# Between a recurrence and the last stage: scales spread by TensorE, the last tile's sums in two parts, the last stage's constants prepared in that tile

## The diff under test

- The last tile's loop is written out on GpSimd and ScalarE. SyncE loads the constants for `finish` (weights, rows, spread matrix, norm weights) in that tile, into storage that `k_scale`, `v_scale` and `squares` no longer need. From step 8 of the tile on GpSimd makes the bf16 parts, one or two operations of 512 elements at the start of each step, 20 steps in all.
- The sums over the last tile are taken in two parts: steps 0 to 23 on ScalarE within the tile's last four steps, and the last 8 steps behind the tile, with one Square on ScalarE and two reductions on VectorE.
- The scales are no longer stored and loaded again. VectorE multiplies them with a block pattern into 128x128, two TensorE matmuls spread them into PSUM, and four VectorE operations apply the norm's weights, all in `delta_scan`.
- The last tile's eight stores of `o` are issued four by SyncE and four by ScalarE.
- `finish` keeps only its item loop: no constant loads, no preparation and no waits for them.

```diff
+class Constants:
+
+
+    def __init__(self, kept, dims):
+        B, D = dims["B"], dims["D"]
+        H2, NT = D // P, 2 * dims["T"] // P
+        at = 0
+
+        def take(words, dt=FP32):
+            nonlocal at
+            at += words
+            view = kept[:, at - words:at]
+            return view if dt == FP32 else view.bitcast(dt)
+
+        self.parts = take(3 * H2 * D // 2, BF16).rearrange("p (k c n) -> p k c n", k=3, c=H2)
+        self.row_parts = take(D, BF16).rearrange("p (k n) -> p k n", k=2)
+        self.wo = take(H2 * D).rearrange("p (c n) -> p c n", c=H2)
+        self.gsc = take(2 * H2 * B).rearrange("p (k c b) -> p k c b", k=2, c=H2)
+        self.identb = take(P // 2, BF16)
+        self.ones = take(P // 2, BF16)
+        self.gn = take(2 * H2).rearrange("p (k c) -> p k c", k=2)
+        self.half = take(NT)
...
-        k_scale = s.sb("k_scale", [P, G, T])
+        k_scale = kept[:].rearrange("p (g t) -> p g t", g=G)
...
-        sums = s.sb("sums", [P, 2, G, NTB])
+        sums = s.sb("sums", [P, 2, G, NTB + 1])
...
+        late = Constants(kept, dims)
+        stage = v_scale[:].rearrange("p g t -> p (g t)")
+        tern = stage[:, 0:H2 * D].bitcast(INT32)
+        ternf = stage[:, H2 * D:2 * H2 * D]
+        rest = stage[:, 2 * H2 * D:3 * H2 * D]
+        rows = stage[:, 3 * H2 * D:3 * H2 * D + 2 * D]
+        folds = squares[:].rearrange("p k e t -> p (k e t)")
+        row_part = folds[:, 0:D].bitcast(BF16)
+        spread = folds[:, D:D + H2 * P + BG]
+        by_batch = folds[:, 2 * D + BG:2 * D + BG + 2 * P]
...
+        LATE, LAST = NTB - 1, TB - 2 * SEG
...
+            if unrolled:
+                for sg in range(G):
+                    segment(NTB - 1, sg, 1, True, False)
+            else:
+                tile(NTB - 1, 1, True, False)
...
-                for tb, slot in ((NTB - 2, 0), (NTB - 1, 1)):
-                    for g in range(G):
-                        store(tb, g, slot)
-                sp.wait_ge(scales_ready, 1)
-                for part in range(2):
-                    sp.dma_start(d["scales"][part].rearrange("(g b) h -> (b h) g", g=G), scales[:, part], allow_slow_non_contiguous=True).then_inc(scales_stored, 16)
-                sp.wait_ge(scales_stored, 32)
+                for g in range(G):
+                    store(NTB - 2, g, 0)
+                sp.wait_ge(v_scaled, done(NTB * G - 1))
+                sp.wait_ge(k_scaled, done(NTB * G - 1))
+                sp.dma_start(tern.rearrange("p (c n) -> p c n", c=H2), d["ternary"].rearrange("(c p) n -> p c n", p=P)).then_inc(late_loaded, 16)
+                sp.dma_start(rows.rearrange("p (k n) -> p k n", k=2), d["rows2"]).then_inc(late_loaded, 16)
+                sp.dma_start(late.wo, d["wo"].rearrange("(c p) n -> p c n", p=P)).then_inc(late_loaded, 16)
+                sp.dma_start(spread, d["spread"]).then_inc(late_loaded, 16)
+                sp.dma_start(late.gn, d["gn"]).then_inc(late_loaded, 16)
+                sp.dma_start(late.half, d["half"][:, 0:2 * T // P]).then_inc(late_loaded, 16)
+                for g in range(G // 2):
+                    store(NTB - 1, g, 1)
...
+                def late_rows(n):
+
+                    if n == 0:
+                        nc.gpsimd.memset(late.ones, 1.0)
+                        later(nc.gpsimd.memset(late.row_parts, 0.0))
+                        pool.wait_ge(late_loaded, 6 * 16)
+                    elif n == 1:
+                        later(nc.gpsimd.tensor_tensor(rows[:, D:2 * D], rows[:, D:2 * D], qs[:, 2:3].broadcast_to([P, D]), ALU.mult))
+                    elif n in (2, 5, 8):
+                        later(nc.gpsimd.tensor_copy(row_part, rows))
+                        at = (n - 2) // 3 * 32
+                        later(nc.gpsimd.tensor_copy(late.row_parts[at:at + 1], row_part[at:at + 1].rearrange("p (k n) -> p k n", k=2)))
+                    elif n in (3, 6):
+                        later(nc.gpsimd.tensor_copy(rest, row_part))
+                    elif n in (4, 7):
+                        later(nc.gpsimd.tensor_tensor(rows, rows, rest, ALU.subtract))
+
+                def late_integers(n):
+
+                    part = late.parts[:, min(max(n - 2, 0) // 3, 2)].rearrange("p c n -> p (c n)")
+                    if n == 0:
+                        later(nc.gpsimd.tensor_copy(ternf, tern))
+                    elif n == 1:
+                        later(nc.gpsimd.tensor_scalar(ternf, ternf, -1.0, 1.0, ALU.add, ALU.mult))
+                    elif n in (2, 5, 8):
+                        later(nc.gpsimd.tensor_copy(part, ternf))
+                    elif n in (3, 6):
+                        later(nc.gpsimd.tensor_copy(rest, part))
+                    elif n in (4, 7):
+                        later(nc.gpsimd.tensor_tensor(ternf, ternf, rest, ALU.subtract))
+                    elif n == 9:
+                        nc.gpsimd.tensor_copy(late.identb, ident[:])
...
+                        if isinstance(tb, int) and tb == LATE and t >= 8:
+                            if t < 18:
+                                late_rows(t - 8)
+                            else:
+                                late_integers(t - 18)
...
+                def total_early(g):
+
+                    act.wait_ge(o_totalled, done(LATE * G + g - 1))
+                    for kind, func in enumerate((ACT.Copy, ACT.Square)):
+                        last = nc.scalar.activation(unused[:, kind, 0:DH * LAST].rearrange("p (e t) -> p e t", t=LAST), o[:, 1, g, :, 0:LAST], func,
+                                                    accum_out=sums[:, kind, g, LATE:LATE + 1])
+                    last.then_inc(o_totalled, 1)
...
+                            if isinstance(tb, int) and tb == LATE and sg == G - 1:
+                                if st == 0 and x == 0:
+                                    act.wait_ge(o_ready, done(LATE * PAIRS + LAST // 2 - 1))
+                                total_early(st * 2 + x)
...
-                    if not isinstance(tb, int) or tb > 0:
+                    if (not isinstance(tb, int) or tb > 0) and not (isinstance(tb, int) and tb == LATE and sg == G - 1):
                         total(tb - 1, sg, 1 - slot)
+                    if isinstance(tb, int) and tb == LATE and sg == G - 2:
+                        total(tb - 1, G - 1, 1 - slot)
...
-                tiles(act, segment)
-                with act.Fori(0, G) as g:
-                    total(NTB - 1, g, 1)
+                tiles(act, segment, unrolled=True)
+                act.wait_ge(o_ready, done(NTB * PAIRS - 1))
+                act.wait_ge(o_totalled, done(NTB * G - 1))
+                nc.scalar.activation(unused[:].rearrange("p k n -> p (k n)").rearrange("p (g e t) -> p g e t", g=G, e=DH),
+                                     o[:, 1, :, :, LAST:TB], ACT.Square).then_inc(last_squared, 1)
+                for g in range(G // 2, G):
+                    dst = d["o"][g * BG:(g + 1) * BG, :, LATE * TB:NTB * TB].rearrange("b (h e) t -> (b h) e t", h=NH)
+                    act.dma_start(dst, o[:, 1, g]).then_inc(o_stored[1], 16)
...
+                dve.wait_ge(o_ready, done(NTB * PAIRS - 1))
+                nc.vector.tensor_reduce(sums[:, 0, :, NTB], o[:, 1, :, :, LAST:TB], AX.XY, ALU.add)
+                dve.wait_ge(last_squared, 1)
+                step(nc.vector.tensor_reduce(sums[:, 1, :, NTB], unused[:].rearrange("p k n -> p (k n)").rearrange("p (g n) -> p g n", g=G),
+                                             AX.X, ALU.add))
                 dve.wait_ge(o_totalled, done(NTB * G - 1))
-                nc.vector.tensor_reduce(tot[:, 0], sums[:, 0], AX.X, ALU.add)
-                step(nc.vector.tensor_reduce(tot[:, 1], sums[:, 1], AX.X, ALU.add))
+                step(nc.vector.tensor_reduce(tot[:, 0:2], sums[:], AX.X, ALU.add))
...
-                nc.vector.tensor_scalar(scales[:, 1], tot[:, 4], -1.0, None, ALU.mult).then_inc(scales_ready, 1)
+                step(nc.vector.tensor_scalar(scales[:, 1], tot[:, 4], -1.0, None, ALU.mult))
+
+                to = by_batch[:, 0:P].rearrange("p (l n) -> p l n", l=BG)
+                dve.wait_ge(late_loaded, 6 * 16)
+                nc.vector.tensor_tensor(to, scales[:].rearrange("p (a k) g -> p a (k g)", a=1).broadcast_to([P, BG, 2 * G]),
+                                        spread[:, H2 * P:H2 * P + BG].rearrange("p (l a) -> p l a", a=1).broadcast_to([P, BG, 2 * G]),
+                                        ALU.mult).then_inc(batch_ready, 1)
+                dve.wait_ge(spread_done, 1)
+                for hf in range(H2):
+                    of = p_o[0][:, hf * P:(hf + 1) * P].rearrange("p (l k g) -> p k g l", l=BG, k=2)
+                    scale, shift = (late.gsc[:, k, hf].rearrange("p (g l) -> p g l", g=G) for k in range(2))
+                    nc.vector.tensor_scalar(scale, of[:, 0], late.gn[:, 0, hf:hf + 1], None, ALU.mult)
```

(141 more changed lines are left out.)

## The program it belongs to

```python
def _step(Sst, inputs):                       # 256 steps, per sequence and head
    q_t, k_t, v_t, a_t, b_t = inputs
    Sk = einsum('bhde,bhe->bhd', Sst, k_t)
    update = b * einsum('bhd,bhe->bhde', v_t - a_t * Sk, k_t)
    Sst = a * Sst + update
    return Sst, einsum('bhde,bhe->bhd', Sst, q_t)
g = outs.reshape(B, S, 16, 16)
mu = mean(g, axis=(1, 3)); var = mean(square(g), axis=(1, 3)) - square(mu)
g = (g - mu) * rsqrt(var + 1e-5)
y = g.reshape(B, S, 256) * gn_scale + gn_bias
h = h + (out_gate * y @ Wo + bo)
x = _layernorm(h)
x_int = clip(round(x / scale), -127, 127)
h = h + einsum('bsi,oi->bso', x_int * scale, ternary_weight - 1.0) + bias
```

## Where the time went without the edit

| | us |
|---|---|
| median of 3 runs | 4044.07 (4042.59 to 4044.13) |
| the profiled execution's own time | 4041.8 |
| its span in the trace | 4039.9 |

### Its profile

The page is one execution under the profiler, slowest core; times in us unless marked ns, Lnnn a source line. Parts: engine busy times, 40 slices in busy tenths (PEclk is TensorE's granted clock), DMA queues, the critical chain, the costliest instruction groups (busy, mean ns, idle before and its releaser), DMA issues. The chain is left out here.

```text
span 4039.9 us, 63192 instructions
## 1 busy us (share of the span) xinstructions
PE 3681.0 (91%) x15663; PEld 2373.0 (59%) x15663; DVE 3291.2 (81%) x4512; ACT 2104.9 (52%) x4289; POOL 2330.0 (58%) x2899
## 2 busy tenths in 40 slices
PE   8994999999999999729999999999999999998598
PEld 7883565655556565415555555555555555565487
DVE  5554577767777676769999999999999999997597
ACT  2211666666666666644445544445545545444464
POOL 5521333232333323228888888888888888765463
PEclk9996999999999999969999999999999999999799
DMA  3321143343433434350011110111101111201784
GB/s 108 117 73 61 49 79 80 68 90 65 79 80 71 88 64 79 71 135 24 23 42 31 36 36 21 48 35 31 42 19 44 31 42 32 30 0 15 229 289 165
DMA packets 651718, 275.04 MB, mean 68 GB/s; under 512 B 549089, under 2 KB 589682, under 8 KB 651634
## 3 DMA queue, kind: packets, MB, share of 16 engines
q1 hardware_dynamic: 638834, 253.17, 24.8%
q10 hardware_dynamic: 8704, 16.78, 1.5%
q0 software_dynamic: 4096, 4.20, 0.6%
HBM read 137.75 MB, written 136.32 MB: 68 GB/s over the span
## 5 line engine op out<-in xcount | busy, mean ns | idle before, releaser
L1286 ACT ACTIVATE scan_S<-scan_S,scan_alpha 128x256 f32<-128x256 f32 x2048 | 790.1, 448 | 863.2 <-DVE scan_Sq L1353 628.3
L1209 POOL TENSOR_TENSOR scan_uk<-scan_u,scan_qk 128x512 f32<-128x512 f32 x1024 | 1106.7, 1102 | 84.4 <-POOL scan_u L1199 79.4
L1463 PE MATMUL scan_S<-scan_uk,scan_ident 128*128 128x512 f32 x2048 | 1026.4, 616 | 93.2 <-POOL scan_uk L1209 60.5
L1475 PEld LDWEIGHTS scan_p_o<-scan_Sq,scan_ident 128*128 128x128 f32 x4096 | 778.9, 190 | 322.9 <-issue 243.1
L1475 PE MATMUL scan_p_o<-scan_Sq,scan_ident 128*128 128x256 f32 x4096 | 967.5, 379 | 0.0
L1343 DVE TENSOR_TENSOR scan_Sk<-scan_S,scan_qk 128x1024 f32<-128x1024 f32 x512 | 626.2, 1223 | 29.5 <-PE scan_S L1463 24.8
L1463 PEld LDWEIGHTS scan_S<-scan_uk,scan_ident 128*128 128x128 f32 x2048 | 344.4, 189 | 513.0 <-POOL scan_uk L1209 408.6
L1347 DVE TENSOR_REDUCE scan_r<-scan_Sk 128x64 f32<-128x1024 f32 x512 | 627.0, 1225 | 19.6 <-issue 1.1
L1353 DVE TENSOR_TENSOR scan_Sq<-scan_S,scan_qk 128x1024 f32<-128x1024 f32 x512 | 621.3, 1214 | 2.0 <-PE scan_S L1463 2.0
L924 PE MATMUL lay_p_y<-lay_w,lay_hid 128*128 128x256 f32 x2048 | 457.2, 381 | 33.0 <-ACT lay_hid L829 33.0
L924 PEld LDWEIGHTS lay_p_y<-lay_w,lay_hid 128*128 128x128 f32 x2048 | 384.1, 190 | 98.3 <-issue 45.9
(11 more groups left out here) (211 smaller groups left out, 4621.0 us busy)
## 6 DMA issues: line engine op xcount, KB each, us to landing
scratch_qkv<-lay_conv_out SPq DMA_DIRECT2D x384, 128.0 KB, 3.4
scan_qk<-scratch_qkv SPq DMA_DIRECT2D x128, 256.0 KB, 2.8
scratch_residual<-emb_x SPq DMA_DIRECT2D x64, 256.0 KB, 2.0
lay_res<-scratch_residual ACTq DMA_DIRECT2D x32, 512.0 KB, 4.5
scratch_hidden<-lay_h SPq DMA_DIRECT2D x32, 512.0 KB, 3.7
scratch_gate<-lay_gate SPq DMA_DIRECT2D x32, 512.0 KB, 4.6
scan_v<-scratch_qkv SPq DMA_DIRECT2D x64, 256.0 KB, 3.7
scratch_o<-scan_o SPq DMA_DIRECT2D x64, 256.0 KB, 4.6
```

The source lines that it names most:

```text
L1209: nc.gpsimd.tensor_tensor(uk[x][:, gs], us, over_d(1, slot, at, t), ALU.mult).then_inc(uk_ready[x], 1)
L1286: last = nc.scalar.activation(S[x][:, g], S[x][:, g], ACT.Copy, scale=alpha[:, x * GC + g, bass.ds(n, 1)])
L1463: last = nc.tensor.matmul(S[x][:, bank * 2:bank * 2 + 2].rearrange("p g e d -> p (g e d)"), ident[:], uk[x][:, bank * 2:bank * 2 + 2].rear ...
L1475: last = nc.tensor.matmul(p_o[slot][:, 0:2 * G * DH], ident[:], Sq[:, slot, e].rearrange("p t g d -> p (t g d)"), start=(e == 0), stop=(e ...
```

## On the chip

Change in run time: -0.55%.

| | before | after |
|---|---|---|
| median, us | 4042.68 (4041.71 to 4044.13, 6 runs) | 4020.58 (4019.7 to 4022.72, 6 runs) |
| ratio, 95% interval | | 0.9945 (0.9934 to 0.9957) |
| span of the profiled execution, us | 4039.9 | 4019.2 |

22.1 us were gained between the medians, 20.7 between the two traces. 4023 (4015 to 4033) had been forecast, from a median of 4044.07.

A forecast was written before the change was run, and what follows sets the result against it. A serial chain, not an engine, was taken to set the 55 us between recurrence and steady last stage; 17 and 9 us gained (26), less 5 given back in the last tile, gave 4023 us, range 4015 to 4033.

The forecast's parts named there:

- the seam between recurrence and last stage: From the last `o`, TensorE nearly idle for 55 us behind a serial chain; cutting it in two places gains 26 us.
- The scales' trip through DRAM: At the last stage's start: scales stay on chip, stores of `o` end the stage, first item load 17 us sooner.
- The constants' loads and preparation: In the last stage: norm 6.5 us behind the load instead of 9, gating 2.1 instead of 8.9; another 9 us.
- The cost in the last tile: Last tile: 20 steps with extra GpSimd operations lose 0.1 to 1 us each, as do doubled ScalarE totals; 5 us back.
- The strongest rival: Last tile: GpSimd copies over 2 us each, written-out loop stalls on code; loses 35 us, about 4053 us; slower: chance 0.03.

## Looking back

### Why the prediction was right

The main cause of the gain is that the seam between recurrence and last stage became shorter: from the last `o` to the first projection it took 54.72 us and takes 29.22. That is 25.5 us; the forecast had 26 for it. The runs divide it:

- **The scales' trip through DRAM is the largest part.** With it alone put back the first projection came 13.1 us later and the kernel took 4033.4 us, only 7.4 less than the kernel before on the same chip (4040.8) instead of 22.1. The forecast had the trip's end as what the stage waits for, and the stores of `o` in its place once it is gone: "first item load 17 us sooner". Measured: 34.24 us behind the last `o` before, 18.21 after, so 16.0. The written expectation that the trip alone would be worth 7 us, hiding behind the stores, was wrong: its two small stores took 14.9 us to land and ended 10 us behind the stores of `o`, even though they were issued 7 us sooner behind the last `o` than in the kernel before.
- **The constants' loads and preparation are the second.** Put back alone, they moved the first projection by 7.6 us, and the kernel took 4027.8 us, 13.0 less than the kernel before on the same chip. With scales and sums as before, they are worth 10.5 us (54.72 less 44.25, the kernel in which only they were moved). The forecast had 9: norm 6.5 us behind the load (measured 6.4, before 8.95) and gating 2.1 us behind norm (measured 2.2, before 8.9).
- **The split sums are worth 1.9 to 3.4 us at the first projection.** ScalarE's totals took 13 us behind the last tile before, but with the scales on chip and whole sums the first load was only 2.7 us later and the projection 3.4, because the stores of `o` run until 16 us behind the last `o` meanwhile. With the trip and whole sums both put back, the projection moved by 15.0 us, 1.9 more than with the trip alone.
- **The cost in the last tile was mis-sized.** The forecast gave back 5 us for GpSimd's insertions and ScalarE's doubled totals. Measured: 0.3 us over the 32 steps (226.45 us after, 226.16 before). The forecast had priced each insertion by a two-operand product of 1.27 us against a wait of 0.84. But a cast of 512 elements takes 0.61 us on GpSimd and leaves 0.46 of its wait; GpSimd's waits in the kernel before are 0.84 to 1.18 us, one in each half step, and only every second one has to take an insertion. With the insertions but whole sums the tile took 226.07 us, so the longer ones, of 1.27 us, cost nothing either. With the early sums but no insertions it took 226.43: the 0.3 us come with ScalarE's early sums.
- **About the same 5 us were lost elsewhere, so the total fitted by luck** (21 us of gain forecast, 22.1 measured). In the traces the recurrence began 1.6 us earlier, but its tiles ahead of the last took 5.3 us more. At one tile boundary TensorE sat idle for 2.0 us waiting for ScalarE, its granted clock fell to 0.69 on average over the next 5.5 us, and the following step came 1.8 us later than before, where the idle time was 1.8 us and the clock stayed at 1.00. That dip is not in all kernels: with the constants put back it is missing, and the tiles ahead of the last took 2.6 us more than before; in the other changed kernels they took 3.8 to 6.3. Another piece is common to all of them. At two tile boundaries (2523 and 3006 us) VectorE stood for 3.5 to 4.0 us with nothing in the profile to wait for, in all seven traces of changed kernels; in the one of the kernel before it stood 1.3 and 1.1, and 1.2 and 1.0. At the second of them the kernel after lost 2.2 us, the other changed ones 1.2 to 1.9. The DMA view shows loads of instructions just then, five of 8 KB within 10 us, but as many in the kernel before, so what in the change does it stays open. Seven traces stand against a single one of the kernel before, whose executions spread over 8 us (4037.2 to 4045.3). Another 0.8 us lies behind the first projection.
- **A loss that the forecast lacked:** the stores of `o` that now end the stage run at 144 GB/s instead of 174. It is the tiles' place in memory: with one small tile widened from 16 to 256 B a partition they ran at 174 again, and the first load came 2.3 us sooner behind the last `o`. Issuing all of them from one queue made no difference. In the kernel before the stores' rate was hidden by the scales' chain, which landed 14.6 us behind them.

The strongest rival, copies of over 2 us each on GpSimd and stalls of the written-out loop, did not happen: 0.61 us a copy and 0.3 us in the tile.

### What to carry to other kernels

At a seam between two stages, write down each chain that ends behind the last result, with its length counted from there, and take the longest away first; a shorter one is worth only what sticks out behind the next (here the sums: 13 us of work, 2.7 us at the first load). A few kilobytes sent through DRAM to change their layout cost over 10 us where a small matmul took 1.2, and preparation of constants fitted free into the waits of an engine in a balanced loop, in pieces of 0.6 to 1.3 us, one or two every 7 us, where each wait was about 1 us. When a tile is added ahead of others, compare the rate of the DMAs whose tiles it moves.

### What the hardware showed unexpectedly

- Stores of 128 B pieces from tiles shifted by a 16 B tile ran at 144 GB/s, with a 256 B tile in its place at 174, with one queue or two.
- Two DMAs of 4 KB with single numbers as pieces took 10.5 us to land in the kernel before, 11.2 when issued just as 2 MB of stores ended, and 14.9 when issued while these were under way.
- TensorE's granted clock, of its two levels (1.2 and 2.4 GHz), fell behind 2.0 us of idle time at one tile boundary and stayed at the upper one behind 1.8 us at the same boundary of the kernel before, but also behind 2.05 us at another boundary of the kernel after; the recurrence lost about 1.8 us by the one dip.
- VectorE stood for 3.5 to 4.0 us at two boundaries of a loop whose code the change doesn't touch, in all seven changed kernels, where it stood for two waits of about 1 us each in the kernel before. The profile names nothing that it waited for.
